# Four buffer sets for the split queries and keys between the scans, half of them ahead of the shared expert; the attention program of TensorE without its loop

## The chip, the cores and the metric

One core of a Trainium2 chip runs the whole program. The metric is the device time of one execution in microseconds (us); less is better. The engines are PE (TensorE, with its weight loads as PEld), DVE (VectorE), ACT (ScalarE), POOL (GpSimd) and SP (SyncE, which issues most DMAs). Each runs its own list of instructions in order, and they meet through semaphores.

## What is computed

Two layers on x of shape (4, 2048, 256), float32:

```
layer 0:  xn = layernorm(x)
          s  = state-space scan over 2048 steps, 16 states a channel, + D_skip * rmsnorm(xn)
          g  = silu(shared expert(xn) + routed experts(xn))     # top-2 of 8, weights truncated
          x  = x + s * g
layer 1:  xn = layernorm(x)
          q, k, v = xn Wq + bq, xn Wk + bk, xn Wv + bv           # 16 heads of 16
          s  = differential attention(q, k, v) Wp + bp
          g  = silu(top-2 of 8 experts, capacity 2560 rows each)
          x  = x + s * g
```

Queries and keys go to the attention stage in three bfloat16 parts each (the value, what rounding left of it, and what rounding left of that), so that products of parts give the float32 scores.

## The kernel before, in words

`build_first_layer` runs, for each of the four batch entries, `scan_batch` and then `turnover`. A turnover is the stage between two scans: for the batch entry just scanned it adds the gated result to x, normalises, computes values, routing and the projections to q and k, and stores all that in DRAM; for the next entry (`nxt`) it computes the scan's inputs and the shared expert. There are five turnovers: one ahead of the first scan (no q and k), three full ones, and a last one without a next entry. Each ends when all five engines reach the barrier behind its block (line 91, then line 53). After the last, the second layer's experts run (`run_experts`), then attention (`attend`), then the output.

The order of work in a turnover is written out by hand for every engine, as a list of calls at the end of its program. In a full turnover of the kernel before, PE runs `counts`, `shared`, `projections`; DVE runs `choose`, `place_rows`, `soft_plus`, `shared_top`, `clamp`, `split_low`, `shared_out`, `inputs`, `shared_prob`, `gate_rows`, `split_projections`; ACT ends with `hidden`, `tanhs`, `bc_low`, `logs`, `roots_out`, `shared_ex`, `gates`, `split_projections`. POOL scatters 32 tiles of rows once `place_rows` has computed the places (line 693).

The q and k projections are 16 steps n (q or k, two halves of the 256 outputs, four blocks of 512 positions). For a step:

- PE multiplies into bank (n+2)%4 (line 242, two float32 products, four instructions in the trace); from step 4 on it first waits for step n-4 to be read (`s.qr`).
- ACT writes the first part (line 632, `s.q1`); from step 2 on it first waits until the buffer set is stored: `act.wait_ge(q_st[n % 2], 48 * (n // 2))`.
- DVE subtracts that part from the bank (line 468, `s.qr`); ACT rounds the rest to the second part (line 636, `s.q2`); DVE computes the third (line 473, `s.q3`).
- SP issues one DMA of 128 KB for each part (line 117), and each adds 16 to `q_st[n % 2]`.

On ACT, the second part of step n-1 is queued behind the first part of step n; on DVE the third part of step n-1 is queued behind the subtraction of step n. SP issues the stores of x, v, the places and gates of the chosen rows (lines 110 and 111, after `s.gated`) and then the three parts of step 0, 1, ... in that order.

In `attend`, PE runs 64 heads in two halves each: a `step` has 8 slots of four scores (line 1345), four products for the running maximum (lines 1330 and 1332) and one product with the values (line 1353). PE, ACT and SP each run a hardware loop of 16 iterations over four heads; DVE one of 64 iterations over one head. PE's loop is

```
with pe.Fori(0, HEADS // 4) as g:
    for j in range(4):
        for half in range(2):
            step(4 * g + j, 8 * g + 2 * j + half, j, half)
```

The jumps back are line 1413 (PE), 1442 (ACT) and 1512 (DVE).

Of the kernel before, what the change touches and what calls it, by code (L numbers as in the profile page):

```python
# [7 lines left out]
BF16 = mybir.dt.bfloat16  # L8
I32 = mybir.dt.int32
U32 = mybir.dt.uint32  # L10
ALU = mybir.AluOpType
# [43 lines left out]
    return named(clear=clear, **found)  # L55


def turnover(nc, done, nxt, io, m):

    with ExitStack() as ctx:  # L60
# [6 lines left out]
                       "proj q1 qr q2 q3 q_st0 q_st1")  # L67
# [7 lines left out]
        xn = xr  # L75
        bcx, r1 = m.sT[0:96, 0, :], m.sT[0:96, 1, :]
        p2 = m.work[0:96, 8192:9216].bitcast(BF16)
        parts = m.work[:, 9216:10752].bitcast(BF16).rearrange("p (n j t) -> p n j t", n=3, j=2)
        xflat = flat3(m.x)
        vs = xflat[:, 0:2 * 4 * VW].rearrange("p (j i c) -> p j i c", j=2, i=4)  # L80
        qr1 = xflat[:, 2 * 4 * VW:2 * 4 * VW + 2 * BANK].rearrange("p (j t) -> p j t", j=2)
        x_in = (s.x_in0, s.x_in1, s.x_in2, s.x_in3)
        v_st, q_st = (s.v_st0, s.v_st1), (s.q_st0, s.q_st1)
# [7 lines left out]
        with nc.Block() as block:  # L91

            @block.sync
            def _(sp):
                if first:
                    for g in range(4):
                        sp.dma_start(xp[:, bass.ts(g, 4), :], io.x[nxt:nxt + 1, bass.ts(g, BANK), :].rearrange("o (i p) d -> p (o i) d", p=P)).then_inc(x_in[g], 16)
                    for g in range(4):
                        sp.wait_ge(x_in[g], 16)
                    return  # L100
                x1 = io.x1[done:done + 1, :, :].rearrange("o (i p) d -> p (o i) d", p=P)
                for g in range(2):
                    rows = bass.ts(g, 8)
                    sp.wait_ge(s.x1, 8 * (g + 1))
                    sp.dma_start(x1[:, rows, :], m.x[:, rows, :]).then_inc(s.stored, 16)
                for g in range(4):
                    sp.wait_ge(s.v_out, 4 * (g + 1))
                    sp.dma_start(io.vp[:, bass.ts(g, 4), H1 * done:H1 * (done + 1), :].rearrange("p i h c -> p i (h c)"), vs[:, g % 2, :, 0:D]).then_inc(v_st[g % 2], 16)
                sp.wait_ge(s.gated, 2)
                sp.dma_start(io.places[done:done + 1, :, :, :].rearrange("o p k i -> (o p) k i"), m.gidx).then_inc(s.kept, 16)  # L110
                sp.dma_start(io.gates[done:done + 1, :, :, :].rearrange("o p k i -> (o p) k i"), m.gate).then_inc(s.kept, 16)
                for n in range(16):
                    w, k, g = n // 8, n // 4 % 2, n % 4
                    for part, made in ((0, s.q1), (1, s.q2), (2, s.q3)):
                        sp.wait_ge(made, n + 1)
                        dst = (io.qp, io.kp)[w][done:done + 1, 8 * k:8 * k + 8, part, :, bass.ts(g, BANK)].rearrange("o h d t -> (o h) d t")
                        sp.dma_start(dst, parts[:, part, n % 2, :]).then_inc(q_st[n % 2], 16)
                sp.wait_ge(s.stored, 32)
                for j in range(2):
                    sp.wait_ge(v_st[j], 32)  # L120
                    sp.wait_ge(q_st[j], 48 * 8)
                sp.wait_ge(s.kept, 32)

            @block.tensor
            def _(pe):
# [106 lines left out]
                def projections():  # L232
                    for n in range(16):
# [12 lines left out]
                if first:  # L246
                    turn_r()
                    deltas(0, 8)
                    bcs()
                    turn_x(0, 8)  # L250
                    shared()
                elif nxt is None:
                    turn_y(0, TILES)
                    turn_n()
                    values()
                    counts()
                    projections()
                else:
                    turn_y(0, 8)
                    turn_r()  # L260
                    deltas(0, 4)
                    turn_y(8, TILES)
                    deltas(4, 8)
                    bcs()
                    turn_x(0, 4)
                    turn_n()
                    values()
                    turn_x(4, 8)
                    counts()
                    shared()  # L270
                    projections()
# [5 lines left out]
            def _(dve):  # L277
# [69 lines left out]
                def soft_plus():  # L347
                    for k in range(KD):
                        dve.wait_ge(s.t_ln, k + 1)
                        dve.scalar_tensor_tensor(m.lnd[:, k, :], m.lnd[:, k, :], 0.0, t1[:, k, :], ALU.max, ALU.add).then_inc(s.sp, 1)  # L350
# [109 lines left out]
                def split_projections():  # L460
                    for n in range(17):
                        if n < 16:
# [5 lines left out]
                            dve.scalar_tensor_tensor(qr1[:, n % 2, :], m.bank[(n + 2) % 4], (m.bq, m.bk)[w][:, k:k + 1], parts[:, 0, n % 2, :],  # L468
                                                     ALU.add, ALU.subtract).then_inc(s.qr, 1)
                        if n:  # L470
                            o = n - 1
                            dve.wait_ge(s.q2, n)
                            dve.tensor_tensor(parts[:, 2, o % 2, :], qr1[:, o % 2, :], parts[:, 1, o % 2, :], ALU.subtract).then_inc(s.q3, 1)

                if first:
                    prep_stats()
# [10 lines left out]
                elif nxt is None:  # L487
# [4 lines left out]
                    choose()  # L492
                    place_rows()
                    gate_rows()
                    split_projections()
                else:
                    prep_stats()
                    prep_norm()
# [4 lines left out]
                    split_high()  # L503
                    values_out()
                    choose()
                    place_rows()
                    soft_plus()
                    shared_top()
                    clamp()
                    split_low()  # L510
                    shared_out()
                    inputs()
                    shared_prob()
                    gate_rows()
                    split_projections()
                if nxt is not None:
                    dve.wait_ge(s.count, 1)
                    dve.tensor_copy(m.taken, m.bank[4][0:1, 0:1]).then_inc(s.flag, 1)
# [2 lines left out]
            def _(act):  # L521
# [103 lines left out]
                def split_projections():  # L625
                    for n in range(17):
                        if n < 16:
# [4 lines left out]
                            act.activation(parts[:, 0, n % 2, :], m.bank[(n + 2) % 4], ACT.Identity, bias=(m.bq, m.bk)[w][:, k:k + 1]).then_inc(s.q1, 1)  # L632
                        if n:
                            o = n - 1
                            act.wait_ge(s.qr, n)
                            act.copy(parts[:, 1, o % 2, :], qr1[:, o % 2, :]).then_inc(s.q2, 1)

                if first:
                    prep_roots()
# [13 lines left out]
                elif nxt is None:  # L653
# [1 line left out]
                    root()  # L655
                    evac_n()
                    gates()
                    split_projections()
                else:
                    silu_half()  # L660
                    prep_roots()
# [17 lines left out]
                    split_projections()  # L679

            @block.gpsimd
            def _(pool):
# [549 lines left out]
def attend(nc, io, m):  # L1232

    with ExitStack() as ctx:
# [19 lines left out]
        with nc.Block() as block:  # L1254
# [71 lines left out]
            def _(pe):  # L1326
# [415 lines left out]
```

## Time and profile before

| | |
|---|---|
| median of 3 runs | 6144.6 us (6139.37 to 6152.18) |
| profiled execution | 6161.56 us, span 6160.1 us, granted clock 0.931 |
| busy share of the span | PE 84%, DVE 70%, ACT 56%, POOL 23%, PEld 35% |
| full turnovers | about 387 to 584, 858 to 1058 and 1333 to 1532 us |
| last turnover | about 1806 to 1948.5 us |
| attention | about 2840 to 6007 us |

The busy shares are means over stages with different limits; what the change touches is read from the stretch of a turnover in which the parts are stored and from the jumps of the loops in attention. The wait named behind an engine's idle time is the one that ended last.

### The profile page before, as it was taken

The numbers are of one execution on the slowest core, as the hardware profiler recorded it, in microseconds if no ns is written. First come the engines' busy times: TensorE is split into PE (matmuls) and PEld (weight loads), VectorE is DVE, ScalarE is ACT, GpSimd is POOL, SyncE is SP. The second block draws the span as 40 slices with busy tenths as digits, with TensorE's granted clock in tenths as the row PEclk, the third lists the DMA queues.
The fourth block names the chain that finished last, engine by engine and source line by source line (L and its number), as shares of the span: only waits on it lengthen the run. The fifth ranks groups of instructions, "written<-read, shape, count | busy, mean of one in ns | idle before, by whom it ended". The sixth has DMA issues, their size and how long they took to land. (4 is left out here: it accounts for less than half of the span.)

```text
span 6160.1 us, 100922 instructions
## 1 busy us (share of the span) xinstructions
PE 5162.5 (84%) x32123; PEld 2170.2 (35%) x32123; DVE 4326.9 (70%) x5419; ACT 3432.2 (56%) x5923; POOL 1429.8 (23%) x885
## 2 busy tenths in 40 slices
PE   5775775775765999996779999999999999999995
PEld 3242232233222666552223333333333333333334
DVE  5984984984982111114568888888888888888884
ACT  5654663763651111111447777777777777777772
POOL 2844853852862000003750000000000000000004
PEclk8997996997997999997889999999999999999997
DMA  3203003002003121222321111111111111111114
GB/s 116 78 28 96 1 22 102 0 14 92 4 18 113 58 68 61 65 65 81 93 73 27 32 31 28 28 36 27 27 35 28 28 32 31 28 27 36 27 27 164
DMA packets 351511, 300.27 MB, mean 49 GB/s; under 512 B 169184, under 2 KB 320992, under 8 KB 350432
## 3 DMA queue, kind: packets, MB, share of 16 engines
q1 hardware_dynamic: 336192, 251.90, 14.3%
q0 software_dynamic: 14848, 42.09, 2.1%
q8 instruction: 295, 4.83, 0.3%
q14 instruction: 176, 1.44, 0.1%
HBM read 175.78 MB, written 117.57 MB: 48 GB/s over the span
## 5 line engine op out<-in xcount | busy, mean ns | idle before, releaser
L1438 ACT ACTIVATE at_E<-at_ps 128x512 f32<-128x512 f32 x4096 | 2151.7, 603 | 992.0 <-PE at_ps L1345 925.5
L1455 DVE TENSOR_REDUCE at_mpart<-at_ps 128x1 f32<-128x1024 f32 x2080 | 2444.1, 1216 | 366.0 <-PE at_ps L1332 285.2
L1345 PE MATMUL at_ps<-at_qs,at_ks 98*128 98x512 bf16 x4096 | 1273.2, 393 | 87.3 <-issue 64.5
L1353 PE MATMUL at_ps<-at_E,at_vst 128*32 128x256 f32 x16400 | 1129.6, 394 | 0.0
L1330 PE MATMUL at_ps<-at_ks,at_qs 64*128 64x512 bf16 x2080 | 707.4, 394 | 197.5 <-DVE at_A L1480 78.2
L1332 PE MATMUL at_ps<-at_kb,at_qb 64*128 64x512 bf16 x2080 | 707.5, 394 | 0.0
L1555 POOL TENSOR_TENSOR at_f<-at_f,at_sig 128x1024 f32<-128x1024 f32 x16 | 37.1, 2348 | 2868.0 <-ACT at_sig L1585 2868.0
L1345 PEld LDWEIGHTS at_ps<-at_qs,at_ks 98*128 98x128 bf16 x4096 | 318.9, 98 | 932.0 <-ACT at_E L1438 622.1
L843 POOL TENSOR_TENSOR l_work<-l_work 128x1024 f32<-128x1024 f32 x256 | 604.3, 2361 | 79.6 <-DVE l_work L852 71.4
L739 PE MATMUL l_ps<-l_bc,l_sel 96*128 96x512 bf16 x1024 | 313.3, 395 | 327.1 <-DVE l_work L852 126.6
L1353 PEld LDWEIGHTS at_ps<-at_E,at_vst 128*32 128x32 f32 x16400 | 434.9, 111 | 426.9 <-ACT at_E L1438 183.2
L1087 PE MATMUL ff_ps<-ff_xt,ff_w 128*128 128x512 f32 x1280 | 558.0, 594 | 0.8 <-ACT ff_xt L1133 0.8
L777 PE MATMUL l_ps<-l_work,l_ident 128*128 128x512 f32 x1024 | 491.3, 602 | 5.1 <-DVE l_work L873 5.1
L1140 ACT ACTIVATE ff_g<-ff_ps 128x512 f32<-128x512 f32 x160 | 95.5, 597 | 682.5 <-PE ff_ps L1087 682.4
L1330 PEld LDWEIGHTS at_ps<-at_ks,at_qs 64*128 64x128 bf16 x2080 | 181.1, 93 | 783.6 <-issue 345.3
L1155 DVE TENSOR_TENSOR ff_ht<-ff_g,ff_ps 128x512 f32<-128x512 f32 x160 | 109.9, 687 | 487.9 <-ACT ff_g L1140 487.9
L801 ACT ACTIVATE l_ps<-l_lnd,l_adec 128x1024 f32<-128x1024 f32 x256 | 286.1, 1117 | 240.9 <-DVE l_work L865 240.4
L837 POOL TENSOR_TENSOR l_work<-l_u,l_work 128x512 f32<-128x512 f32 x256 | 324.4, 1267 | 399.6 <-ACT l_work L788 399.6
L1087 PEld LDWEIGHTS ff_ps<-ff_xt,ff_w 128*128 128x128 f32 x1280 | 243.9, 191 | 291.5 <-issue 288.5
L873 DVE TENSOR_TENSOR l_work<-l_work,l_ps 128x1024 f32<-128x1024 f32 x256 | 310.0, 1211 | 0.3
L865 DVE TENSOR_TENSOR_SCAN l_work<-l_ps,l_carry,l_work 128x1024 f32<-128x1024 f32 x128 | 299.7, 2341 | 7.3 <-issue 7.3
L865 DVE TENSOR_TENSOR_SCAN l_work<-l_ps,l_work 128x1024 f32<-128x1024 f32 x128 | 291.8, 2280 | 16.7 <-ACT l_ps L801 10.3
(199 smaller groups left out, 4665.9 us busy)
## 6 DMA issues: line engine op xcount, KB each, us to landing
at_ks<-kp SPq DMA_DIRECT2D x396, 64.0 KB
ff_xin<-xd SPq DMA_DIRECT2D x41, 512.0 KB, 4.4
xd<-l_zero SPq DMA_DIRECT2D x4, 5120.0 KB, 33.3
yd<-ff_yout SPq DMA_DIRECT2D x40, 512.0 KB, 3.2
at_qs<-qp SPq DMA_DIRECT2D x132, 128.0 KB
at_qb<-qp SPq DMA_DIRECT2D x132, 128.0 KB
qp<-l_work SPq DMA_DIRECT2D x96, 128.0 KB
kp<-l_work SPq DMA_DIRECT2D x96, 128.0 KB
```

Source lines behind the costliest of these rows:

```text
L739: mm = pe.matmul(dst[:, q, :], m.sel[:, bass.ts(row, P)], m.bc3[:, t0 + BANK * q:t0 + BANK * (q + 1)], start=True, stop=True)
L777: mm = pe.matmul(y[:, q, :], m.ident[:], hc[i % 2][:, bass.ts(q, BANK)], start=False, stop=True, skip_group_check=True)
L837: pool.tensor_tensor(w[i % 2][:, HI], m.u[:, k, t0 + BANK:t0 + HALF], Bs[i % 2], ALU.mult).then_inc(s.wb, 1)
L843: pool.tensor_tensor(bx[i % 2], w[i % 2], inv[i % 2], ALU.mult).then_inc(s.bx, 1)
L865: dve.tensor_tensor_scan(h[i % 2], flat(pdec), bx[i % 2], m.carry[:, k, n:n + 1] if t0 else 0.0, ALU.mult, ALU.add).then_inc(s.h, 1)
L1087: mm = pe.matmul(HID[mt % 2][:, half, :], m.w1[:, e, k, col:col + P], m.xt[:, c % 2, k, :], start=(k == 0), stop=(k == KD - 1))
L1330: pe.matmul(ring[n % 2][:, 0, :], m.qs[0:64, buf, bass.ts(i, P)], m.ks[0:64, buf, bass.ts(2 * kh, BANK)], start=True, stop=True)
L1332: pe.matmul(ring[n % 2][:, 1, :], m.qb[64:P, buf, bass.ts(i, P)], m.kb[64:P, buf, bass.ts(kh, BANK)], start=True, stop=True).then_inc(s.ri ...
L1345: pe.matmul(S[chunk_bank(u, l)], m.ks[0:STACK + 2, j, bass.ts(kt, P)], m.qs[0:STACK + 2, j, half * QB + hf * BANK:half * QB + (hf + 1) * B ...
L1353: mm = pe.matmul(O[32 * q:32 * q + 32, :], m.vst[:, par, 2 * sl + kk, :], m.E[:, sl % 4, kk, bass.ts(q, QG)], start=(sl == 0 and kk == 0), ...
L1438: act.activation(m.E[:, sl % 4, c // 2, bass.ts(c % 2, BANK)], S[chunk_bank(u, l)], ACT.Exp, scale=SCALE).then_inc(s.ex, 1)
L1455: dve.tensor_reduce(m.mpart[:, job:job + 1], ring[n % 2].rearrange("p a b -> p (a b)"), AX_X, ALU.max).then_inc(s.ring_free, 1)
```

## The change

Turnover: the parts get four buffer sets (`QBUFS = 4`) and four semaphores. Two of the three rings lie in `sT[:, 1, :]`, whose rows 0 to 95 also hold `r1`; so `split_low` and `bc_low`, which read `r1`, move forward, and ACT waits for `s.r2` ahead of step 0. In the full turnovers the first eight steps (q) run ahead of `shared` on PE, ahead of `soft_plus` on DVE and ahead of `hidden` on ACT; the other eight (k) stay at the end. SP issues the places and gates behind the first eight steps instead of ahead of step 0. The last turnover keeps all 16 steps at its end. Attention: PE's loop becomes plain Python, so its 128 steps stand in the program one after the other; ACT, DVE and SP keep their loops.

```diff
+QBUFS = 4
...
-        parts = m.work[:, 9216:10752].bitcast(BF16).rearrange("p (n j t) -> p n j t", n=3, j=2)
+        ring = lambda ap: ap.bitcast(BF16).rearrange("p (j t) -> p j t", j=QBUFS)
+        parts = [ring(m.sT[:, 1, 0:1024]), ring(m.sT[:, 1, 1024:2048]), ring(m.work[:, 9216:10240])]
...
-                sp.wait_ge(s.gated, 2)
-                sp.dma_start(io.places[...
-                sp.dma_start(io.gates[...
                 for n in range(16):
+                    if n == 8:
+                        sp.wait_ge(s.gated, 2)
+                        sp.dma_start(io.places[...
+                        sp.dma_start(io.gates[...
...
-                        sp.dma_start(dst, parts[:, part, n % 2, :]).then_inc(q_st[n % 2], 16)
+                        sp.dma_start(dst, parts[part][:, n % QBUFS, :]).then_inc(q_st[n % QBUFS], 16)
...
                     counts()
+                    projections(0, 8)
                     shared()
-                    projections()
+                    projections(8, 16)
...
                     choose()
+                    split_low()
                     place_rows()
+                    split_projections(0, 8)
                     soft_plus()
                     shared_top()
                     clamp()
-                    split_low()
                     shared_out()
                     inputs()
                     shared_prob()
                     gate_rows()
-                    split_projections()
+                    split_projections(8, 16)
...
+                    if lo == 0 and nxt is not None:
+                        act.wait_ge(s.r2, 2)
...
-                            if n >= 2:
-                                act.wait_ge(q_st[n % 2], 48 * (n // 2))
+                            if n >= QBUFS:
+                                act.wait_ge(q_st[n % QBUFS], 48 * (n // QBUFS))
...
                     evac_n()
+                    bc_low()
                     soft()
                     evac_x(4, 8)
+                    split_projections(0, 8)
                     hidden()
                     tanhs()
-                    bc_low()
                     logs()
                     roots_out()
                     shared_ex()
                     gates()
-                    split_projections()
+                    split_projections(8, 16)
...
-                with pe.Fori(0, HEADS // 4) as g:
-                    for j in range(4):
-                        for half in range(2):
-                            step(4 * g + j, 8 * g + 2 * j + half, j, half)
+                for h in range(HEADS):
+                    for half in range(2):
+                        step(h, 2 * h + half, h % 4, half)
```

## Rows read from the trace of the kernel before

**Rows 1.** What ACT waited for, 503 to 580 us: total, times, longest.
```profile
ACT l_work L632 <- DMA qp<-l_work: 33.0, 8, 5.7
ACT l_work L632 <- DMA kp<-l_work: 23.3, 6, 3.9
```

**Rows 2.** Timeline, first full turnover: start, length, engine, line, operation [idle before <-releaser].
```profile
515.37 0.69 ACT L632 ACTIVATE l_work<-l_ps,l_bq 128x512 bf16<-128x512 f32 x1 [3.89 <-DMA qp<-l_work]
```

**Rows 3.** Windows there: length, busy PE, PEld, DVE, ACT, POOL, PEclk, DMA share, GB/s.
```profile
512.60:515.40 2.80, 1.19 (x3) 0.19 (x1) 0.00 (x0) 0.03 (x1) 0.00 (x0) 1.00 0.45 132
515.40:517.80 2.40, 0.90 (x2) 0.63 (x3) 1.35 (x2) 1.16 (x2) 0.00 (x0) 0.92 0.03 10
```

**Rows 4.** Lines 117 and 91 there: duration ns min/median/max, first and last start.
```profile
L117 SPq DMA_DIRECT2D qp<-l_work x24: 586/598/752, 504.1 to 542.9; - x24
L117 SPq DMA_DIRECT2D kp<-l_work x24: 598/598/599, 543.5 to 580.3; - x24
...
L91 SPq COMPARE_BRANCH  x1: 33/33/33, 583.7 to 583.7; - x1
```

**Rows 5.** SP's timeline there: places and gates.
```profile
503.25 0.34 SPq L110 DMA_DIRECT2D places<-l_gidx  x1
503.64 0.44 SPq L111 DMA_DIRECT2D gates<-l_gate  x1
```

**Rows 6.** DVE's timeline there.
```profile
455.76 0.37 DVE L403 COPY l_count<-l_ps 128x128 f32<-128x128 f32 x1 [0.73 <-PE l_ps L207]
...
463.27 4.50 DVE L350 SCALAR_TENSOR_TENSOR l_lnd<-l_lnd,l_work 128x2048 f32<-128x2048 f32 x2
...
479.27 1.23 DVE L365 TENSOR_SCALAR l_lnd<-l_lnd 128x2048 f32<-128x2048 f32 x1 [9.86 <-issue]
...
482.42 1.22 DVE L358 CAST l_bc<-l_sT 32x2048 bf16<-32x2048 f32 x1
...
485.99 1.08 DVE L458 COPY l_nat<-l_ps 128x256 f32<-128x256 f32 x3
```

**Rows 7.** PE's timeline there.
```profile
455.49 10.12 PE L213 MATMUL l_ps<-l_wr,l_x0T 128*128 128x8 f32 x64
...
493.99 7.03 PE L242 MATMUL l_ps<-l_xnT,l_wq 128*128 128x512 f32 x16
503.94 5.28 PE L242 MATMUL l_ps<-l_xnT,l_wq 128*128 128x512 f32 x8 [2.93 <-DVE l_x L468]
```

**Rows 8.** Last turnover: SP's timeline, then line 91.
```profile
1866.12 41.91 SPq L117 DMA_DIRECT2D qp<-l_work  x24
...
L91 POOLq DRAIN  x1: 2665/2665/2665, 1905.9 to 1905.9; - x1
...
L91 SPq EVENT_SEMAPHORE  x1: 17/17/17, 1948.5 to 1948.5; - x1
```

**Rows 9.** Jumps back in attention: PE's 16, DVE's from 3200 us on, DVE's in 3440:3590.
```profile
L1413 PEldq COMPARE_BRANCH  x16: 76/3354/3977, 3206.3 to 6003.4; - x16
...
L1512 DVEq COMPARE_BRANCH  x61: 50/56/56, 3208.2 to 6005.3; - x61
...
L1512 DVEq COMPARE_BRANCH  x4: 56/56/56, 3445.1 to 3581.2; - x4
```

**Rows 10.** What PE waited for, 3200 to 6008 us, and line 1442 in 3380:3400.
```profile
PE at_ps L1345 <- issue: 46.3, 15, 3.5
...
L1442 ACTq FUSED_REGOPS  x1: 59/59/59, 3394.8 to 3394.8; - x1
```

**Rows 11.** Timeline and granted clock around one jump of PE, and a short gap of PE.
```profile
3390.85 2.06 ACT L1438 ACTIVATE at_E<-at_ps 128x512 f32<-128x512 f32 x4 [0.55 <-PE at_ps L1345]
...
3396.50:3401.30 4.80, 4.77 (x25) 1.20 (x25) 2.35 (x2) 2.17 (x4) 0.00 (x0) 0.50 0.47 134
...
2946.49 0.39 PE L1330 MATMUL at_ps<-at_ks,at_qs 64*128 64x512 bf16 x1 [0.96 <-issue]
```

**Rows 12.** DMA queues, 3400 to 3570 us: packets, MB, share.
```profile
q8 instruction: 13, 0.21, 0.5%
```

More of the change, by code:

```diff
@@ L66, in turnover @@
                        "logit lgt stop diff ex s1 s2 prob pmax count flag hid relu sqr out acc "
-                       "proj q1 qr q2 q3 q_st0 q_st1")
+                       "proj q1 qr q2 q3 q_st0 q_st1 q_st2 q_st3")
         tiled = lambda ap: ap.rearrange("p (i d) -> p i d", d=D)
@@ L82, in turnover @@
         x_in = (s.x_in0, s.x_in1, s.x_in2, s.x_in3)
-        v_st, q_st = (s.v_st0, s.v_st1), (s.q_st0, s.q_st1)
+        v_st, q_st = (s.v_st0, s.v_st1), (s.q_st0, s.q_st1, s.q_st2, s.q_st3)
         pm, psm = m.pmv, m.psmall
@@ L108, in _ @@
                     sp.dma_start(io.vp[:, bass.ts(g, 4), H1 * done:H1 * (done + 1), :].rearrange("p i h c -> p i (h c)"), vs[:, g % 2, :, 0:D]).then_inc(v_st[g % 2], 16)
-                sp.wait_ge(s.gated, 2)
-                sp.dma_start(io.places[done:done + 1, :, :, :].rearrange("o p k i -> (o p) k i"), m.gidx).then_inc(s.kept, 16)
-                sp.dma_start(io.gates[done:done + 1, :, :, :].rearrange("o p k i -> (o p) k i"), m.gate).then_inc(s.kept, 16)
                 for n in range(16):
+                    if n == 8:
+                        sp.wait_ge(s.gated, 2)
+                        sp.dma_start(io.places[done:done + 1, :, :, :].rearrange("o p k i -> (o p) k i"), m.gidx).then_inc(s.kept, 16)
+                        sp.dma_start(io.gates[done:done + 1, :, :, :].rearrange("o p k i -> (o p) k i"), m.gate).then_inc(s.kept, 16)
                     w, k, g = n // 8, n // 4 % 2, n % 4
@@ L120, in _ @@
                     sp.wait_ge(v_st[j], 32)
-                    sp.wait_ge(q_st[j], 48 * 8)
+                for j in range(QBUFS):
+                    sp.wait_ge(q_st[j], 48 * 16 // QBUFS)
                 sp.wait_ge(s.kept, 32)
@@ L230, in shared, with projections @@
                                   start=True, stop=True).then_inc(s.out, 1)
-                def projections():
-                    for n in range(16):
+                def projections(lo, hi):
+                    for n in range(lo, hi):
                         w, k, g = n // 8, n // 4 % 2, n % 4
@@ L256, in _ @@
                     counts()
-                    projections()
+                    projections(0, 16)
                 else:
@@ L458, in shared_out, with split_projections @@
                         dve.tensor_copy(m.nat[:, i, :], m.bank[5 + i % 3][:, 0:D]).then_inc(s.acc, 1)
-                def split_projections():
-                    for n in range(17):
-                        if n < 16:
+                def split_projections(lo, hi):
+                    for n in range(lo, hi + 1):
+                        if n < hi:
                             w, k = n // 8, n // 4 % 2
@@ L467, in split_projections @@
                                 dve.wait_ge(s.q3, n - 1)
-                            dve.scalar_tensor_tensor(qr1[:, n % 2, :], m.bank[(n + 2) % 4], (m.bq, m.bk)[w][:, k:k + 1], parts[:, 0, n % 2, :],
+                            dve.scalar_tensor_tensor(qr1[:, n % 2, :], m.bank[(n + 2) % 4], (m.bq, m.bk)[w][:, k:k + 1], parts[0][:, n % QBUFS, :],
                                                      ALU.add, ALU.subtract).then_inc(s.qr, 1)
-                        if n:
+                        if n > lo:
                             o = n - 1
                             dve.wait_ge(s.q2, n)
-                            dve.tensor_tensor(parts[:, 2, o % 2, :], qr1[:, o % 2, :], parts[:, 1, o % 2, :], ALU.subtract).then_inc(s.q3, 1)
+                            dve.tensor_tensor(parts[2][:, o % QBUFS, :], qr1[:, o % 2, :], parts[1][:, o % QBUFS, :], ALU.subtract).then_inc(s.q3, 1)
                 if first:
@@ L494, in _ @@
                     gate_rows()
-                    split_projections()
+                    split_projections(0, 16)
                 else:
@@ L623, in gates, with split_projections @@
                         act.activation(m.gate[:, k, :], m.dgate[:, k, :], ACT.Sigmoid).then_inc(s.gates, 1)
-                def split_projections():
-                    for n in range(17):
-                        if n < 16:
+                def split_projections(lo, hi):
+                    if lo == 0 and nxt is not None:
+                        act.wait_ge(s.r2, 2)
+                    for n in range(lo, hi + 1):
+                        if n < hi:
                             w, k = n // 8, n // 4 % 2
                             act.wait_ge(s.proj, n + 1)
-                            if n >= 2:
-                                act.wait_ge(q_st[n % 2], 48 * (n // 2))
-                            act.activation(parts[:, 0, n % 2, :], m.bank[(n + 2) % 4], ACT.Identity, bias=(m.bq, m.bk)[w][:, k:k + 1]).then_inc(s.q1, 1)
-                        if n:
+                            if n >= QBUFS:
+                                act.wait_ge(q_st[n % QBUFS], 48 * (n // QBUFS))
+                            act.activation(parts[0][:, n % QBUFS, :], m.bank[(n + 2) % 4], ACT.Identity, bias=(m.bq, m.bk)[w][:, k:k + 1]).then_inc(s.q1, 1)
+                        if n > lo:
                             o = n - 1
                             act.wait_ge(s.qr, n)
-                            act.copy(parts[:, 1, o % 2, :], qr1[:, o % 2, :]).then_inc(s.q2, 1)
+                            act.copy(parts[1][:, o % QBUFS, :], qr1[:, o % 2, :]).then_inc(s.q2, 1)
                 if first:
@@ L657, in _ @@
                     gates()
-                    split_projections()
+                    split_projections(0, 16)
                 else:
@@ L678, in _ @@
                     gates()
-                    split_projections()
+                    split_projections(8, 16)
             @block.gpsimd
```

1 line of the change is left out of this document (removed).

## The prediction

> **What bounds the kernel now.** I read the waits first, then the timeline, the windows and the lines of the two places that the change touches, and last the jumps of the attention loop.
>
> At the end of the first full turnover, ACT spends 33.0 + 23.3 = 56.3 us in 14 waits for DMAs of the parts [rows 1], and the timeline shows one such wait ahead of a first part: 3.89 us of idle for 0.69 us of work [rows 2]. The windows show why. In 2.80 us three stores of 128 KB pass at 132 GB/s; in the next 2.40 us, while ACT and DVE make the next set, the queue is nearly empty, 10 GB/s [rows 3]. There are two buffer sets, but only one is under way: q2 of step n-1 is queued on ACT behind q1 of step n, and q1 of n waits for the store of n-2. So a step is a round trip: q1 0.69, q2 and q3 after it, three issues, the landing. SP needs 0.598 us for an issue, and its 48 issues run from 504.1 to 580.9: 76.8 / 16 = 4.80 us a step, 583.7 at the barrier [rows 4].
>
> In attention PE has 15 waits on "issue", 46.3 us, the longest 3.5 [rows 10]: its jump back, line 1413, takes 3354 ns in the median [rows 9]. Behind it the granted clock is 0.50 (1.2 GHz) in a window of 4.80 us in which PE has one slot's 25 products [rows 11]. What both cost follows from heads: three heads without a jump of PE take (3581.2 - 3445.1) / 3 = 45.37 us; 60 heads took 6005.3 - 3208.2 = 2797.1, and 60 x 45.37 = 2722. The 15 jumps cost 75 us, 5.0 each: 3.1 idle and some 1.9 at the lower clock [rows 9].
>
> **The three full turnovers.** With four sets q1 of n waits for the store of n-4, so three round trips can overlap: 3 x 4.8 us of latency per 3 steps, 1.6 us a step. That is under the other bounds: PE 7.03 / 4 = 1.76 a step [rows 7], DVE and ACT with 1.35 and 1.16 in the second window [rows 3], which holds one step's pair of instructions of each, and SP: an issue follows the one before 0.05 us after its end (503.25 + 0.34 to 503.64 [rows 5]), so 3 x (0.598 + 0.05) = 1.95. SP is the bound: 24 issues in 15.6 us for eight steps. Both ends: the DMA queue itself moved a set in 2.80 us [rows 3], 22.4 us for eight; PE's 1.76 gives 14.1. I take 15.6, as SP's row is an occupancy and the 2.80 holds one set's latency; the upper end is a rival below.
>
> What the first half costs ahead of the shared expert, step by step. On DVE `split_low`, 485.99 - 482.42 = 3.57 us, now stands before `place_rows`, 463.27 - 455.76 = 7.51 [rows 6]. So DVE's first subtraction starts at 455.76 + 3.57 + 7.51 = 466.8 instead of the places alone ending at 463.3. PE does steps 0 to 3 from 455.5 to 462.5, then waits for that subtraction; steps 4 to 7 take 4 x 1.76 = 7.0 or, at DVE's and SP's pace, up to 7.8, so the shared expert's first product starts at about 474.9 instead of 455.49: 19.4 us later [rows 7]. Everything behind it (hidden, tanh, `clamp`) moves by that, since DVE stood idle 9.86 us ahead of `clamp` at 479.27 [rows 6]; DVE's own work fits before it: half the split ends by about 479, 6.1 us of soft plus and the like behind it, 485, against 498.7. From there DVE is 3.57 shorter. So the end of `gate_rows`, and the places' DMA, move by 19.4 - 3.57 = 15.8, to 519.1 [rows 5]. If PE runs these steps at half clock (5.28 us for two steps in one row [rows 7]), it is 2 to 4 us more.
>
> POOL's scatter starts 3.6 us later, behind the moved `split_low`, and ACT's wait for `r2` lies behind `evac_n`, long after it; neither is late. Behind SP's places and gates only the second half is queued now, and the first half's stores no longer wait for the gates.
>
> End: 519.1, places and gates 0.87 [rows 5], eight steps 15.6, and from the last issue to the barrier 583.7 - 580.9 = 2.8 [rows 4]: 538.3 instead of 583.7. That is 45.4 saved, three times: 136 us. Moving the half ahead is by itself about neutral (15.8 later at the start, 15.6 less at the end); the buffers give the gain.
>
> **The last turnover.** All 16 steps at the end: 1866.1 + 0.9 + 48 x 0.65 + 2.8 = 1901. But POOL's scatter and its drain end at 1905.9 + 2.67 = 1908.6 [rows 8]; that is late next. Saved: 1948.5 - 1908.6 = 40 us.
>
> **Attention.** PE's jumps go. Its instruction stream stays as it is: in the loop too the body is fetched anew, 13 instruction packets of 16 KB in 170 us [rows 12], with no wait of PE between jumps. DVE's jump stays, 56 ns. ACT's loop stays: its register work ends at 3394.8 + 0.06, where its next exponential could have begun at 3390.85 + 2.06 + 0.55 = 3393.46 [rows 10, 11]. Those 1.4 us lie under PE's 3.5 now, and stand alone afterwards: 15 x 1.4 = 21. PE's clock after such a gap: one of 0.96 us was followed by a product of 0.39 us, full speed [rows 11]; one of 3.5 by the lower clock. 1.4 is nearer to the first. So 75 - 21 = 54 us saved; both ends are 75 (no gap remains) and 75 - 15 x (1.4 + 1.9) = 25.
>
> The gap's size is the point on which a rule bears: in the Trainium skill, "Advanced Engine Details and Errata", Control Flow Timing, gives a branch a nominal price of about 108 ns. The trace has 3354 ns in the median here. By that price the loop would be worth 15 x 0.1 = 2 us; the trace differs, and rival 4 has the same outcome.
>
> **Sum.** 136 + 40 + 54 = 230. The profiled execution of 6161.56 becomes 5931; it lies 17 us over the median of 6144.6, so against that 5915. Own range: turnovers 3 x 41 to 3 x 48, last 30 to 42, attention 40 to 72, in all about 200 to 260, so 5885 to 5945.
>
> **Rivals.**
>
> 1. *The DMA queue bounds a set, not SP.* For: a set passed in 2.80 us at share 0.45 and 132 GB/s [rows 3], and nothing in the trace shows two sets at once. Against: a share of 0.45 leaves the engines half free. Eight steps then take 22.4, 6.8 more, in both halves of a full turnover but with only the second half on the path: 3 x 6.8 = 20, and in the last 16 x 2.8 + 1866.1 + 3.7 = 1914.6, 6 more. 5915 + 26 = 5941. In the Trainium skill, "DMA: Bandwidth & Descriptors", Bandwidth, gives a transfer of 64 KB 138 GB/s; a set of 393 KB at that rate takes 2.85 us, an estimate that agrees with the 2.80 of this row and would be this case.
> 2. *ACT's own jump takes the place of PE's.* The gap of 1.4 us drops the clock and the slot behind it costs 1.9 to 2.1 more: attention saves 22 to 25 only, 5915 + 32 = 5947. For: the gap is longer than any after which the rows show full clock; against: it is less than half of PE's.
> 3. *The change doesn't do what it says: stores don't overlap.* If the round trips still follow one another (4.8 us a step), the full turnovers save only what moves under the shared expert: 8 x 4.8 = 38.4 less, minus 15.8 later, minus some 3 us that PE's first half waits for its fifth step, about 20 each, and the last saves nothing. 60 + 54 = 114, 6030. Against: q1 of n has no reason left to wait for n-2.
> 4. *The jump itself is cheap, like DVE's 56 ns [rows 9], and the 3.35 us are another wait.* Attention saves 15 x 0.06, 1 us: 5915 + 53 = 5968. For: nothing shows what PE's sequencer does in that time. Against: 15 of 15 such gaps lie at the jump [rows 9, 10].
> 5. *Slower: the written-out program starves PE.* Each of its instruction packets (13 in 170 us, so about 214 in 2797 us [rows 12]) is fetched only when reached, as the one behind the jump seems to be; at 3.35 us each 716 us, less 15 x 5.0 and the turnovers' 176: 6144.6 + 716 - 251 = 6610. It is slower than before from (176 + 75) / 214 = 1.17 us a packet. Against: the loop's body passes the same packets between jumps, and PE shows no wait there.
>
> **How the numbers follow.** Forecast 0.66, rivals 0.12, 0.10, 0.06, 0.04 and 0.02 in that order. The time is the forecast's, 5915. The range, 5880 to 5980, holds the forecast's own and rivals 1, 2 and 4; rivals 3 and 5 and the tails of the others are left out. A measurement of this kernel can't tell less than 0.2%, 12 us, from no change; faster by more is 0.97, all cases but the last and some remainder: within 0.01, slower 0.02.
>
> **What would show it.** Line 117 at a spacing of about 0.65 us instead of 4.8 a step, and ACT's waits on the DMAs of parts gone or under 10 us; if rival 1 holds they are some 8 us a half. The shared expert's first product 19 us later against the turnover's start. Full turnovers 45 us shorter each, the last 40, with POOL's drain the last to end. Line 1413 gone, the 15 waits on "issue" of PE gone, and in their place waits for ACT of 1.4 us at every fourth head, at full clock; a clock of 0.50 there would be rival 2. Heads at 45.4 us without a sixteenth that is longer. The prediction is wrong if line 117's spacing stays near 4.8, or if PE shows waits at even distances along its program.

## The result, and the profile after

| | before | after |
|---|---|---|
| median of 8 runs | 6143.8 us (6132.7 to 6154.0) | 5980.0 us (5967.8 to 5997.7) |
| ratio | 1 | 0.9735 (95% interval 0.9720 to 0.9749) |
| profiled execution | 6161.6 us | 5987.8 us |
| full turnovers | 198.6, 199.7, 199.6 us | 179.3, 182.6, 182.8 us |
| last turnover | 143.0 us | 118.8 us |
| the four scans, sum | 1097 us | 1076 us |
| attention, from its start to line 1512's (now 1522's) last jump | 3162 us | 3091 us |

Faster by 164 us; the forecast was 230, and 5915 us. The stages are measured between the barriers of line 53, in the two profiled executions, 173.7 us apart: the full turnovers gave 53, the last one 24, attention 71, and 25 came from scans and the first turnover, where nothing was changed.

Times within a turnover are given below from its starting barrier, which is at 386.0 us before and at 379.4 us after for the first full one. There the shared expert's first product moved from 69.5 to 88 us, the places' DMA from 117.3 to 157.8 us, the end from 198.6 to 179.3 us. The lines of SP after the change, to be held against [rows 4, 5]:

```profile
L122 SPq DMA_DIRECT2D qp<-l_sT x16: 589/912/1510, 452.8 to 482.4; - x16
L122 SPq DMA_DIRECT2D qp<-l_work x8: 587/720/1690, 461.7 to 483.6; - x8
...
L116 SPq DMA_DIRECT2D places<-l_gidx x1: 354/354/354, 537.2 to 537.2; - x1
...
L122 SPq DMA_DIRECT2D kp<-l_sT x16: 598/605/750, 538.0 to 553.5; - x16
L122 SPq DMA_DIRECT2D kp<-l_work x8: 598/649/949, 539.3 to 554.1; - x8
...
L95 SPq COMPARE_BRANCH  x1: 33/33/33, 557.9 to 557.9; - x1
```

The second half is as forecast: eight steps in 554.7 - 538.0 = 16.7 us instead of 38. The first half is not: its issues take 912 and 720 ns in the median instead of 598. But the place where the time went is on PE, in the same stretch (start, length, engine, line, operation, idle before and its releaser):

```profile
460.37 7.13 PE L248 MATMUL l_ps<-l_xnT,l_wq 128*128 128x512 f32 x16 [2.49 <-DVE l_x L475]
467.34 4.96 PE L219 MATMUL l_ps<-l_wr,l_x0T 128*128 128x8 f32 x34
473.47 0.17 PE L219 MATMUL l_ps<-l_wr,l_x0T 128*128 128x8 f32 x1 [1.17 <-issue]
476.28 0.17 PE L219 MATMUL l_ps<-l_wr,l_x0T 128*128 128x8 f32 x1 [2.64 <-issue]
479.24 0.17 PE L219 MATMUL l_ps<-l_wr,l_x0T 128*128 128x8 f32 x1 [2.79 <-issue]
...
501.64 0.17 PE L219 MATMUL l_ps<-l_wr,l_x0T 128*128 128x8 f32 x1 [0.32 <-issue]
502.34 1.01 PE L226 MATMUL l_ps<-l_x0T,l_ws 128*128 128x512 f32 x1 [0.53 <-issue]
```

These are the 64 small products of the shared expert's logits, 10.12 us before [rows 7], and 12.2 in the other two full turnovers. The code has no wait between them. 34 run at their pace; then, while the stores run, one comes every 1 to 3 us, and the last ends 34.5 us after the first began. The second and third full turnover show the same after 33 products and take 38.1 us. The windows of these stretches (columns as in [rows 3]) show what ran beside them: SP's stores and POOL's scatter together, up to 197 GB/s, then the rest of the scatter. The last lines are the two DMA queues from 488 to 500 us (packets, MB, share): the scatter's is q0, the stores' is q1.

```profile
460.00:470.00 10.00, 9.63 (x40) 5.80 (x41) 5.72 (x9) 4.74 (x9) 7.56 (x9) 0.99 0.60 173
470.00:484.00 14.00, 3.35 (x16) 3.86 (x17) 9.14 (x9) 3.53 (x7) 11.56 (x9) 0.50 0.69 197
484.00:500.00 16.00, 5.13 (x22) 5.51 (x22) 0.00 (x0) 0.00 (x0) 12.04 (x14) 0.50 0.41 141
...
488.00:500.00 12.00, 3.78 (x16) 4.30 (x17) 0.00 (x0) 0.00 (x0) 9.03 (x10) 0.50 0.31 113
...
q0 software_dynamic: 477, 1.30, 29.9%
q1 hardware_dynamic: 59, 0.05, 1.3%
```

From 488 us on the stores are through but for 0.05 MB, and still only 16 products come in 12 us. So a stall that began under both kinds of traffic goes on while the scatter alone is left.

In the last turnover, ACT's timeline has waits of 8 us for PE's projections which the profile puts down to "remote", that is to no instruction that it could match; they stop when the scatter's last DMA (at 1825.1) is through:

```profile
1819.90 0.69 ACT L642 ACTIVATE l_sT<-l_ps,l_bk 128x512 bf16<-128x512 f32 x1 [8.29 <-remote]
...
1829.80 0.69 ACT L642 ACTIVATE l_sT<-l_ps,l_bk 128x512 bf16<-128x512 f32 x1 [8.71 <-remote]
```

The 60 heads of attention behind the fourth do what was forecast of them. PE's waits from 3089 to 5834 us, against [rows 10]:

```profile
PE at_ps L1356 <- ACT at_E L1448: 16.9, 15, 1.3
```

and DVE's jumps, against [rows 9]:

```profile
L1522 DVEq COMPARE_BRANCH  x61: 50/56/56, 3091.2 to 5831.1; - x61
```

The 15 waits on "issue" are gone, 15 waits for ACT of up to 1.3 us stand in their place, and 60 heads take 2739.9 instead of 2797.1 us.

### The profile page after: what moved, and what is told of

Same layout as the page of the kernel before. It is cut to its first block and busy times, and to the rows that moved or that the text cites. A ratio compares the mean times of both kernels' runs of the same rounds, so it can differ in the third digit from the quotient of the medians.

```text
span 5986.4 us, 94556 instructions
## 1 busy us (share of the span) xinstructions
PE 5067.7 (85%) x32123; PEld 2154.0 (36%) x32123; DVE 4327.4 (72%) x5419; ACT 3429.3 (57%) x5923; POOL 1415.9 (24%) x885
## 5 line engine op out<-in xcount | busy, mean ns | idle before, releaser
L1356 PE MATMUL at_ps<-at_qs,at_ks 98*128 98x512 bf16 x4096 | 1257.7, 389 | 50.6 <-ACT at_E L1448 32.9
L1364 PE MATMUL at_ps<-at_E,at_vst 128*32 128x256 f32 x16400 | 1116.6, 390 | 0.0
```

Of the source, the lines that this page charges most:

```text
L1356: pe.matmul(S[chunk_bank(u, l)], m.ks[0:STACK + 2, j, bass.ts(kt, P)], m.qs[0:STACK + 2, j, half * QB + hf * BANK:half * QB + (hf + 1) * B ...
L1364: mm = pe.matmul(O[32 * q:32 * q + 32, :], m.vst[:, par, 2 * sl + kk, :], m.E[:, sl % 4, kk, bass.ts(q, QG)], start=(sl == 0 and kk == 0), ...
```

## Experiments

Theory A: POOL's scatter and SP's stores, run at the same time, hold up PE; with neither beside it, or with one alone, PE runs at its pace. Against it stands a place in PE's program at which it starves, whatever the traffic (B). C, that the traffic stalls whatever PE runs then, can be true together with A: it says what is hit and not by what.

**Logits ahead of the projections.**

```diff
+                    logits()
                     projections(0, 8)
                     shared()
```

> Against the changed kernel, PE's 64 small products of the shared expert (the logits) run ahead of the first eight projection steps in the full turnovers; nothing else differs. After the change they took 35 us instead of 10.1, and the places left 157.8 us behind the turnover's start. Theory A (the logits stall because POOL's scatter and SP's stores run at the same time): they now lie ahead of both, take about 10 us, the places leave at 128 to 133 us, and the kernel is 3 x 25 to 30 = 75 to 90 us faster than the changed one, 5890 to 5905. Rival B (PE starves at a place of its program, whatever the traffic is): the stall stays in the stream, within the logits or in what follows them, and the time stays at 5980. Rival C (the traffic stalls whatever PE runs then): the projections or the shared expert's large products take the stall, 5940 to 5980.

Measured: 5986.0 us, ratio 0.9739 (0.9718 to 0.9761), the changed kernel's time. The logits took 10.0 to 12.7 us, so the stall does not belong to them. But Theory A's 5890 to 5905 us did not come, and C fits: in the profiled execution the turnovers were still 175, 173 and 160 us long, as what PE runs beside the traffic is late all the same. (That execution took 5965.2 us, the shortest of four, so in the others the stall was probably longer; no profile of them shows it.) B, with its stall in what follows the logits, is not excluded by this run; the scatter left out and the scatter held back, below, exclude it, as PE's program is the changed kernel's there. ACT's timeline shows how the steps are late:

```profile
468.02 0.69 ACT L646 ACTIVATE l_sT<-l_ps,l_bq 128x512 bf16<-128x512 f32 x1 [0.85 <-DMA qp<-l_work]
473.81 0.69 ACT L646 ACTIVATE l_sT<-l_ps,l_bq 128x512 bf16<-128x512 f32 x1 [4.60 <-PE l_ps L250]
484.32 0.69 ACT L646 ACTIVATE l_sT<-l_ps,l_bq 128x512 bf16<-128x512 f32 x1 [9.32 <-remote]
495.12 0.69 ACT L646 ACTIVATE l_sT<-l_ps,l_bq 128x512 bf16<-128x512 f32 x1 [9.61 <-issue]
501.81 0.60 ACT L628 ACTIVATE l_sT<-l_ps 128x512 f32<-128x512 f32 x1 [4.57 <-remote]
```

and PE's, in the same execution, that it had long issued what ACT waits for:

```profile
463.63 9.18 PE L250 MATMUL l_ps<-l_xnT,l_wq 128*128 128x512 f32 x21
472.65 5.31 PE L228 MATMUL l_ps<-l_x0T,l_ws 128*128 128x512 f32 x12
502.46 1.22 PE L228 MATMUL l_ps<-l_x0T,l_ws 128*128 128x512 f32 x1 [24.51 <-ACT l_sT L628]
```

The last projection ended at 472.8 by PE's record; ACT read it at 495.1. The steps came through 10.5 and 10.8 us apart.

**The scatter left out.**

```diff
-                    for i in range(TILES):
-                        pool.indirect_dma_start(io.xd, ...
-                pool.wait_ge(io.scattered, (done + 1) * 16 * 2 * TILES)
```

> The changed kernel without POOL's scatter of the rows to the experts (their input stays zero). Theory A: without that traffic the logits take 10 to 12 us instead of 35 though the stores still run beside them, SP's issues fall from 0.9 to about 0.6 us, a full turnover is 25 us shorter and the last one some 15 to 20 (it is 118.8 long): about 5885. Rival B: the logits still take 35 us. Rival D (the stores alone stall them): above 20 us.

Measured: 5905.5 us, one run, 20 above the 5885 expected, though the stages came out as expected: full turnovers 154.4, 153.3, 154.7 us, the last 98.8; the logits 8.6 to 11.1 us:

```profile
466.73 11.14 PE L219 MATMUL l_ps<-l_wr,l_x0T 128*128 128x8 f32 x64
```

and SP's issues of the first half back at 612 and 598 ns (line 122):

```profile
L122 SPq DMA_DIRECT2D qp<-l_sT x16: 589/612/756, 452.4 to 474.3; - x16
...
L122 SPq DMA_DIRECT2D qp<-l_work x8: 586/598/671, 461.1 to 475.0; - x8
```

So the stores alone do not stall PE, B falls, and the forecast's length of a full turnover (538.3 - 386.0 = 152.3 us) is what the stage takes without the scatter.

**Small stores in the first half.**

```diff
-                        dst = ...[done:done + 1, 8 * k:8 * k + 8, part, ...
-                        sp.dma_start(dst, parts[part][:, n % QBUFS, :])...
+                        few = 1 if n < 8 else 8
+                        dst = ...[done:done + 1, 8 * k:8 * k + few, part, ...
+                        sp.dma_start(dst, parts[part][0:16 * few, n % QBUFS, :])...
```

> The changed kernel with the first eight steps' stores cut from 128 partitions to 16, the same number of DMAs; the other seven heads of q are stored from k's data beside k in the second half, so 24 more DMAs lie there and the sum says nothing. What counts is the logits. If scatter and stores are needed together (A): 10 to 12 us. If the scatter alone stalls them: about 35. If the number of DMAs counts and not their bytes: about 35, with SP's issues still at 0.9 us.

Measured: the logits 10.4 to 12.3 us (the sum, 5989.7, has the added DMAs in it). The scatter alone does not stall the logits either, nor does the number of DMAs; the second kind of traffic has to be there with its bytes:

```profile
473.52 4.08 PE L223 MATMUL l_ps<-l_wr,l_x0T 128*128 128x8 f32 x36
477.76 0.41 PE L223 MATMUL l_ps<-l_wr,l_x0T 128*128 128x8 f32 x3 [0.15 <-issue]
478.51 5.38 PE L223 MATMUL l_ps<-l_wr,l_x0T 128*128 128x8 f32 x25 [0.35 <-issue]
```

**The scatter held back.** The same work, only POOL starts later:

```diff
+                if nxt is not None:
+                    pool.wait_ge(s.q3, 8)
```

> The changed kernel with POOL's scatter of the full turnovers held back until the parts of the first eight steps are made; the last turnover as in the changed kernel. Theory A (scatter and stores together stall PE and SP, neither alone): logits 10 to 12 us, places at 132 to 136 us as without the scatter, the scatter from about 97 to 145 us beside the shared expert and 10 us of the second half's stores: the end at 155 to 160 us, 3 x 20 to 24 less than the changed kernel, 5908 to 5920. Rival (the scatter by itself stalls what PE runs beside it): the shared expert's large products take 20 us more, 5960 to 5980.

Measured: 5929.5 us, ratio 0.9659 (0.9640 to 0.9679), 50 us below the changed kernel and 10 above the expected range; full turnovers 160.3, 160.5 and 160.0 us, places at 136 to 139 instead of 132 to 136. The logits' row of PE's timeline:

```profile
464.81 11.15 PE L219 MATMUL l_ps<-l_wr,l_x0T 128*128 128x8 f32 x64
```

and a window of their first part in which only the stores ran, at 191 GB/s, as much as in the stalled stretch of the changed kernel:

```profile
464.80:472.40 7.60, 7.60 (x49) 7.59 (x48) 5.62 (x8) 3.85 (x7) 0.00 (x0) 0.68 0.54 191
```

So for the logits it is the two kinds together and not the rate. But the scatter alone is not free. In the first full turnover step 8's product (the first four of the 16 below) ended at about 504.9 us by PE's record, no store was under way, and ACT took it at 511.8:

```profile
502.99 7.03 PE L248 MATMUL l_ps<-l_xnT,l_wk 128*128 128x512 f32 x16
...
511.81 0.69 ACT L642 ACTIVATE l_sT<-l_ps,l_bk 128x512 bf16<-128x512 f32 x1 [7.92 <-remote]
```

In the three full turnovers ACT took this product 6.9, 3.9 and 3.1 us after its recorded end; without the scatter it was 0.2 to 0.5.

**Two buffer sets in the new order.**

```diff
-QBUFS = 4
+QBUFS = 2
```

> The changed kernel's order with two buffer sets again, so that one set is under way at a time, as in the kernel before. Theory A in its dose (the stall needs the scatter and several sets of stores at once): the traffic beside the scatter is that of the kernel before, the logits begin later (steps 4 to 7 at some 5 us each, at about 100 us) and take 10 to 15 us instead of 35, the places leave at 145 to 155 us, and the second half takes 8 x 4.8 = 38 us: the end at 188 to 198 us, the kernel at 6050 to 6085. Rival (any store beside the scatter stalls them): the logits take 25 to 35 us and the end lies beyond 205 us.

Measured: 6084.7 us, one run. The logits took 33.8, 33.9 and 31.1 us, full turnovers 201 us: for the logits the dose did not matter, and Theory A's step missed, though the kernel's time lies in its range; the rival's 25 to 35 us came. SP's issues were at 598 ns, as without any scatter; so the longer issues come with the number of sets under way, and the stall of the logits does not. In the last turnover the dose did matter: with two sets it took 144.1 us, as in the kernel before, where PE worked some three steps ahead of ACT. The windows of the logits, with about as much traffic at one set as with four:

```profile
474.00:484.00 10.00, 5.21 (x39) 5.13 (x38) 1.89 (x3) 2.39 (x4) 7.56 (x9) 0.71 0.55 181
484.00:498.00 14.00, 0.85 (x5) 1.44 (x5) 5.07 (x8) 3.00 (x5) 10.64 (x12) 0.50 0.49 157
```

**Half of the logits.** In the turnovers of the changed kernel and of two sets the stall began after 33 to 37 of the 64 products.

```diff
-                        for c in range(KD):
-                            mm = pe.matmul(m.bank[4][...], m.x0T[:, c, ...], m.wr[:, c, :], ...
+                        mm = pe.matmul(m.bank[4][...], m.x0T[:, 0, ...], m.wr[:, 0, :], start=True, stop=True)
```

> The changed kernel with half of the logits' products (the first 128 of 256 inputs only, 32 instead of 64 in the trace). In every turnover of the changed kernel and of the run with two sets the stall set in after 33 to 36 of the 64. Theory F (it takes a number of small products in a row: something fills with them and empties slowly under the traffic): the 32 run in about 4.6 us, the shared expert's large products, 0.43 us apart, go on at their pace or with little delay, places at 130 to 138 us, turnovers 20 to 25 us shorter, 5905 to 5920. Rival G (the traffic stalls PE from some moment on, whatever it runs): the large products wait 1 to 3 us each, the places at 145 to 158 us, 5950 to 5980.

Measured: 5969.2 us, one run; turnovers 174.9, 176.1 and 173.8 us, places at 153 to 155: the time and the places are G's. The 32 products ran in 4.55 us, and F fell all the same:

```profile
465.73 4.55 PE L218 MATMUL l_ps<-l_wr,l_x0T 128*128 128x8 f32 x32
470.14 4.89 PE L224 MATMUL l_ps<-l_x0T,l_ws 128*128 128x512 f32 x5
476.61 0.59 PE L224 MATMUL l_ps<-l_x0T,l_ws 128*128 128x512 f32 x1 [1.59 <-issue]
...
502.16 0.29 DVE L440 COPY l_lg<-l_ps 128x128 f32<-128x128 f32 x1 [20.94 <-remote]
...
502.28 0.60 ACT L622 ACTIVATE l_sT<-l_ps 128x512 f32<-128x512 f32 x1 [26.18 <-remote]
```

DVE's copy at 502.16 waits for the last of the logits' products and for nothing else; that product is recorded to end at 470.28. DVE was idle from 481.2 and ACT from 476.1. So PE's products reach the others up to 32 us after their recorded ends. That PE issues on until something behind it is full, so that the stall of the logits after 33 to 37 products is the same thing seen from the other end, fits these rows (here it ran 32 small and 5 large ones) but is not shown by itself. The ends of PE's products are modelled in the profile, so whether the products or their signals are late is not shown either.

**All steps at the end**, with four sets; on PE, and in the same way on DVE behind `gate_rows` and on ACT behind `gates`:

```diff
-                    projections(0, 8)
                     shared()
-                    projections(8, 16)
+                    projections(0, 16)
```

> The changed kernel with all 16 steps of the full turnovers at the end again, so four buffer sets without the half ahead. The prediction held the half ahead for neutral by itself. Theory A: the logits run ahead of the scatter in 10 us, the places leave at 117.3 - 3.6 = 113.7 us, 48 issues at 0.65 to 0.7 and 3.7 us follow: the end at 149 to 153 us instead of 179, 3 x 26 to 30 less, 5890 to 5902, and some 5 us more where the scatter still runs beside the stores. Rival B: the stall of 25 us stays, the end at 174 to 178 us, 5965 to 5980. Rival E (the half ahead is worth its 15.6 us): slower than the changed kernel.

Measured: 5933.3 us, ratio 0.9654 (0.9632 to 0.9676), 47 us below the changed kernel; full turnovers 156.8, 158.8 and 158.7 us. Rivals B and E fall. Theory A's 5890 to 5902 us missed: the logits run ahead of the stores in 10.11 us, but SP's 48 issues run from 108 to 152 us, the first 24 of them beside the end of the scatter in 26.5 us, the other 24 in 15.2.

```profile
451.69 10.11 PE L219 MATMUL l_ps<-l_wr,l_x0T 128*128 128x8 f32 x64
```

**PE's loop kept**, with the new turnover, and **PE's loop written out alone**, with the old one. The first is this edit, the second its reverse on the kernel before:

```diff
-                for h in range(HEADS):
-                    for half in range(2):
-                        step(h, 2 * h + half, h % 4, half)
+                with pe.Fori(0, HEADS // 4) as g:
+                    for j in range(4):
+                        for half in range(2):
+                            step(4 * g + j, 8 * g + 2 * j + half, j, half)
```

> The changed kernel with PE's hardware loop in attention kept, so the turnover's part alone. The prediction's step (a jump costs PE 3.1 us of idle and some 1.9 at the lower clock; ACT's own jump keeps 1.4): 54 us slower than the changed kernel, 6034; by the heads in the two profiles (every fourth 46.5 us instead of 50 to 51) 57, 6037. Rival (the jump is cheap, the gain of attention lies elsewhere): 5981.

> The kernel before with PE's attention loop written out and nothing else. If the two parts of the change add up: the 72 us that keeping the loop cost the changed kernel, 6073. By the prediction's step: 54, 6091. Rival (the jump is cheap): 6144.

Measured: 6052.2 us (0.9845, 0.9830 to 0.9860), 72 above the changed kernel, where 54 to 57 were expected, and 6076.3 us (0.9893, 0.9872 to 0.9913), 64 us below the kernel before as it ran beside this one and 68 below its median in the table above. The rival, a cheap jump, falls. With the loop kept, the turnovers alone gave 92 us; 92 and the 64 to 68 of attention alone make 156 to 160 of the 164, so the parts nearly add up.

**ACT's loop written out too**, on the changed kernel and on the one with all steps at the end; and with the scatter held back.

```diff
-                with act.Fori(0, HEADS // 4) as g:
-                    for u in range(8):
-                        step(8 * g + u, u)
+                for t in range(2 * HEADS):
+                    step(t, t % 8)
```

> The changed kernel with ACT's loop in attention written out as well. Theory: ACT's jump still costs every fourth head 1.1 us (46.5 against 45.4), 15 times, so 17 us less than the changed kernel, 5963, with heads all at 45.3 to 45.5 us and PE's waits for ACT at line 1356 gone from 23 to about 7 us. Rival: DVE's jump or the loads take its place: no change.

> Four buffer sets, all 16 steps of the full turnovers at the end, PE's and ACT's attention loops both written out. If the two edits add up: 5933 - 17 = 5916, faster than the kernel before and the changed one. If ACT's jump is hidden: 5933.

> The changed kernel with the scatter of the full turnovers held back until the first eight steps' parts are made, and with ACT's attention loop written out too. If they add up (51 and 23 to 28 us): 5901 to 5906, level with the version that has all steps at the end.

Measured: 5957.0 us (0.9695, 0.9682 to 0.9708), 23 below the changed kernel; 5904.7 us (0.9611, 0.9598 to 0.9624), the lowest median of all that do the whole work, 75 below the changed kernel; 5912.0 us (0.9627, 0.9608 to 0.9645), with an interval that overlaps it. Behind the fourth head PE's waits no longer name ACT's exponentials. Without the loop on ACT, on the changed kernel:

```profile
PE at_ps L1341 <- DVE at_A L1489: 74.6, 120, 0.6
PE at_ps L1341 <- DVE at_mpart L1464: 23.4, 59, 0.4
```

60 heads took 2722.9 us, the 60 x 45.37 = 2722 of heads without a jump of PE.

## Why the prediction went wrong

*Right.* One set under way as the bound; three or more behind one another with SP's issue as the new one (15.6 us forecast for eight steps, 16.7 measured); the shared expert's start (19.4 us later forecast, 18 measured); from the places to the end (0.9 + 15.6 + 2.8 = 19.3 us forecast, 21.5 measured); the jump of PE, with ACT's behind it (1.4 us forecast, waits of up to 1.3 measured; 57 us of the 60 heads against 54). The shared expert's start was put at 474.9, where the terms beside it make 473.8 to 474.6, which is of no weight.

*The step that failed* is the one that moved everything behind the shared expert by 19.4 us and no more. It took the logits' 10.12 us along from a place where only the scatter's first 5 us ran beside them, to a place in the middle of scatter and stores, and gave no bound for that; they took 34.5 to 38.1. So in the first one the places left 40.5 us later instead of 15.8: 25 us, nearly all of the 26 to 29 by which the full turnovers missed their 45.4 (19.3, 17.1 and 16.7 were saved). Without the scatter, or with it held back, the same order took 153 to 162 us. The sentence that moving the half ahead "is by itself about neutral" falls with it: it cost 47 us by the medians (5980 against 5933; the three full turnovers of the two profiles differ by 70). With the scatter held back it is neutral: 5929.5 against 5933.3.

The kernel before had the two kinds together in one place, its last turnover, at 183 and 167 GB/s:

```profile
1868.00:1884.00 16.00, 9.70 (x13) 2.94 (x12) 2.96 (x5) 3.37 (x6) 12.33 (x13) 0.68 0.56 183
1884.00:1902.00 18.00, 9.80 (x13) 3.33 (x14) 4.94 (x8) 3.79 (x7) 13.63 (x14) 0.72 0.52 167
```

There ACT took most products 15 to 19 us after their recorded end. But with no scatter beside them, in the full turnovers, it was 15 to 17 us as well, since ACT waited for the buffer sets. A delay of PE's products could not be seen under that, so these rows gave no bound.

*The last turnover* saved 24 of the 40 for the same reason. POOL's drain did not end last; PE's products came late while the scatter ran, and 17 of the 48 stores were left behind it (98.8 us without scatter, 118.8 with).

*Attention* was sized too small: 64 to 72 us by the comparisons instead of 54. The 60 heads gave 57; the rest lies in the first four heads, which the sum left out. From the start of attention they took 365 and 371 us in the two profiles with PE's loop, and 342 to 361 in the nine with PE's loop written out and ACT's kept. Why is open.

*Rival 1* priced the collision of transfers on the stores alone. With the stores alone (no scatter) the second half's eight steps took 15.7 us and not 22.4, so that rival falls: a set took 1.96 us. *Rival 2* falls: the granted clock was 1.00 over the 60 heads, ACT's jumps among them. *Rival 3* falls with the 16.7 us of the second half, *rival 5* with PE's waits above, which name no "issue". *Rival 4*, a cheap jump, falls with the 72 us, and the trace of the kernel before has what nothing shown ahead of the forecast told: in each of the 15 jumps of PE one instruction packet of 16 KB starts 0.9 to 1.5 us into the jump and ends 1.4 to 1.5 us before it does. The DMA queue during the jump of 3392.09 to 3396.06 us (packets, MB, share):

```profile
q8 instruction: 1, 0.02, 1.5%
```

On this point the Trainium skill, "Runtime: NRT & Kernel Launch", Instruction fetch mechanics, says that a taken branch to a target outside the two pages held forces a fetch before execution goes on; the trace agrees: 3354 ns for PE's jump [rows 9], with 16 packets from one jump to the next, and 56 ns for DVE's.

*The rest of the profile's difference.* The scans gained 21 us between the two profiled executions without a change. Over the 14 profiles a scan takes between 267.6 and 275.5 us, mostly in steps of some 3 us, and the kernel before was profiled in an execution with four long ones. The one such step that was followed up is a few us at the lower clock level. The scan before, then the same place after:

```profile
661.00:669.00 8.00, 7.51 (x13) 3.20 (x14) 4.77 (x5) 1.99 (x4) 3.21 (x2) 0.59 0.00 0
```

```profile
634.60:640.60 6.00, 5.59 (x15) 2.58 (x16) 5.78 (x6) 3.00 (x5) 3.90 (x3) 1.00 0.01 1
```

That may be most of the 17 us by which the profiled execution lay above the median; no profile of another execution of that kernel shows it.

## What to carry to other kernels

When a transfer is moved under other work, price that work beside it: ask which other transfers run there, and where no row shows the two kinds together, keep a bound for it. More buffers pay off where one round trip was the bound, whether the work is moved or not. Here they gave the gain of the turnovers (with two sets the new order took 6084.7 us, the old one with the same attention 6076.3), and the move took 47 us of it back, for as long as the scatter ran beside it. A hardware loop with a long body cost its jump on PE and, behind it, on ACT: when the longest goes, look for the next, as ACT's here was worth another 17 to 29 us.

## What the runs showed of the hardware

PE's products, or their signals, were held up by DMA traffic, which no wait in the program names: 10 to 12 us of small products became 31 to 41, and a product reached DVE 32 us after its recorded end, with POOL's indirect stores and SP's direct ones under way together. The stores alone, at 191 GB/s, did nothing of the kind; the scatter alone left the small products at their pace but let ACT have a product 3 to 7 us after its recorded end, and a stall that had begun under both went on under the scatter alone. ACT and DVE meanwhile handed parts to each other at their usual pace: DVE's subtraction began 0.72 us after ACT's first part at 465.2 us, ahead of the stall, and at 476.0, in it. The Trainium skill, "SBUF — State Buffer", Who interferes with whom, says that DMA never contends with a compute engine; as to the memory's ports no run here speaks, but for PE as a whole the measurement differs. PE's instruction packets are not the cause by what the trace shows: those in the stalled turnovers took 0.9 to 1.3 us, as elsewhere, and in the first full one none was fetched between 67 and 134 us, so PE went on at 123 us without one. On which path the products or signals are held up is open, and so is whether the profiler's own recording takes part in it.
